# A shared feed-forward in 11 full chunks, rows of x by accumulating fp32 transposes, and one zero fill on ScalarE's queue

## The diff under test

The shared blocks become 384 columns wide, the last one 256, so that all 11 chunks have 128 columns; `PIECES` lists the chunks of each pair of blocks, 24 in the first pair and 20 in the second, where there were 24 and 24. The buffers of the weights grow by 64 columns. The rows of `x` are made by two fp32 transposes that accumulate in the same PSUM bank, in place of two fp32r matmuls with an identity. `rows` is filled with zeros once, by seven DMAs that ScalarE issues before its loop over the halves. To make room, `xin` takes the place of a part of `h_hi`, so SyncE waits for a part of the first pair before it loads rows, and ScalarE waits for the experts' last stores ahead of the second pair. The combines are spread over the pieces of the second pair.

```diff
-    SB = I_SH // I
+    HC = (I + P - 1) // P
+    IW = HC * P
+    WIDTHS = [min(IW, I_SH - n * IW) for n in range(-(-I_SH // IW))]
+    SB = len(WIDTHS)
...
-    ZTILES = -(-(SLOTS + 1) // (BH - 1))
-    ROWS = ZTILES * (BH - 1) * P
+    ZFILLS = 7
+    ZTILES = -(-(SLOTS + 1) // ZFILLS)
+    ROWS = ZTILES * ZFILLS * P
...
-    CH = UNITS * HC
+    PIECES = [[(l, c) for l in range(UNITS) for c in range(WIDTHS[2 * which + l // NG] // P)] for which in range(2)]
+    CHT = sum(len(pieces) for pieces in PIECES)
...
-    COMBINE_AT = 2 * HC
+    COMBINE_AT = [2 * HC + t * (len(PIECES[1]) - 2 * HC) // NT for t in range(NT)]
...
-                    sp.dma_start(rows_z[:, bass.ds(i, 1), :, :].rearrange("p i n t -> p (i n) t"),
-                                 zeros[:, :].unsqueeze(1).to_broadcast([P, ZTILES * T // P, P])).then_inc(zero_in, 16)
...
+                sp.wait_ge(y_done, 1 + YT * SPAIRS * half + TPG * (UNITS - 1))
+                sp.sem_inc(passed[3], 1)
                 for n in range(3):
                     load_rows(n)
...
-            def gate_up(n, l, j, g):
-                for c in range(HC):
-                    i = l * HC + c
-                    m = P if c < HC - 1 else TAIL
-                    for banks, off, done, free in ((G_BANK, 0, g_done, si_done), (U_BANK, I, u_done, mu_done)):
-                        pe.wait_ge(free, 1 + CH * n + max(i - 1, 0))
-                        o = banks[i % 2][0:m, :]
+            def gate_up(which, before, l, j, g):
+                for i, (_, c) in [(i, piece) for i, piece in enumerate(PIECES[which]) if piece[0] == l]:
+                    for banks, off, done, free in ((G_BANK, 0, g_done, si_done), (U_BANK, IW, u_done, mu_done)):
+                        pe.wait_ge(free, 1 + before + max(i - 1, 0))
                         for k in range(KT):
-                            cols = slice(off + c * P, off + c * P + m)
+                            cols = slice(off + c * P, off + (c + 1) * P)
                             toks = slice(g * GRP, (g + 1) * GRP)
+                            o = banks[i % 2][:, :]
...
-                    for c in range(HC):
-                        kr = P if c < HC - 1 else TAIL
+                    for c in range(len(pieces)):
...
-                        nc.tensor.matmul(o, xt_hi[:, k, cols], ident_r[:, :], start=True, stop=False)
-                        last = nc.tensor.matmul(o, xt_lo[:, k, cols], ident_r[:, :], start=False, stop=True)
+                        nc.tensor.matmul(o, xt_hi[:, k, cols].bitcast(F32), ident[:, :], start=True, stop=False, is_transpose=True)
+                        last = nc.tensor.matmul(o, xt_lo[:, k, cols].bitcast(F32), ident[:, :], start=False, stop=True,
+                                                is_transpose=True)
...
+            act.wait_ge(zero_z, 1)
+            for i in range(ZFILLS):
+                act.dma_start(rows_z[:, i:i + 1, :, :].rearrange("p i a t -> p (i a) t"),
+                              zeros[:, :].unsqueeze(1).to_broadcast([P, ZTILES * T // P, P])).then_inc(zero_in, 16)
             with act.Fori(0, HALVES) as half:
...
+                act.wait_ge(ye_out, 16 + 16 * first_tile(act, E))
+                act.sem_inc(passed[4], 1)
+                pair(1, lambda j: (1, LATE * half + E - 1 + j))
```

More of the change, by code:

```diff
@@ L71, in adaln_ffn @@
     GU_AT = [{3 * HC: 1, (NG + 2) * HC: 2}, {1: 1}]
-    DN_AT = [{2 * HC - 1: 0, (NG + 1) * HC: 1}, {(NG + 1) * HC: 1}]
-    COMBINE_AT = 2 * HC
+    DN_AT = [{2 * HC - 1: 0, PIECES[0].index((NG + 1, 0)): 1}, {PIECES[1].index((NG + 1, 0)): 1}]
+    COMBINE_AT = [2 * HC + t * (len(PIECES[1]) - 2 * HC) // NT for t in range(NT)]
     RT = DK ** -0.25
-    assert HALVES == 2 and I_SH == 4 * I and E % 2 == 0 and DK == 32 and BPAIRS == NG and UPB == DC == 2
+    assert HALVES == 2 and SB == 4 and I_SH % P == 0 and E % 2 == 0 and DK == 32 and BPAIRS == NG and UPB == DC == 2
     ctx = ExitStack()
@@ L130, in adaln_ffn @@
             ctxT = sb(att, "ctxT", [P, DC, T])
+            zeros = sb(att, "zeros", [P, P])
         with ExitStack() as ffn:
@@ L161, in adaln_ffn @@
             with ExitStack() as shared:
-                hid = sb(shared, "hid", [P, 2, GRP])
                 h_hi = sb(shared, "h_hi", [P, 2, HC, GRP], F32R)
                 h_lo = sb(shared, "h_lo", [P, 2, HC, GRP], F32R)
+                hid = sb(shared, "hid", [P, 2, GRP])
+            xin = sb(ffn, "xin", [P, T])
             xe_hi, xe_lo = sb(ffn, "xe_hi", [P, KT, P], F32R), sb(ffn, "xe_lo", [P, KT, P], F32R)
@@ L170, in adaln_ffn @@
             dn_hi, dn_lo = [dn_hi0, dn_hi1], [dn_lo0, dn_lo1]
+            with ExitStack() as between:
+                sb(between, "between", [P, 4 * HC * GRP + GRP - (T + 2 * KT * P + I + 2 * HC * P + 2 * HC * T)])
+                ye = sb(between, "ye", [P, T])
         rows = nc.dram_tensor("rows", [ROWS, T], F32, kind="Internal").ap()
-        rows_z = rows.rearrange("(i p s) (a t) -> p i (s a) t", i=BH - 1, p=P, t=P)
+        rows_z = rows.rearrange("(i p s) (a t) -> p i (s a) t", i=ZFILLS, p=P, t=P)
         bank = [ctx.enter_context(nc.psum_tensor(f"bank{i}", [P, 512], F32)) for i in range(8)]
@@ L266, in _ @@
             load_x(0, 0)
-            sp.wait_ge(zero_z, 1)
             with sp.Fori(0, HALVES) as half:
@@ L279, in moves, with load_block @@
                     load_mask(half * BH + i + 1)
-                    sp.dma_start(rows_z[:, bass.ds(i, 1), :, :].rearrange("p i n t -> p (i n) t"),
-                                 zeros[:, :].unsqueeze(1).to_broadcast([P, ZTILES * T // P, P])).then_inc(zero_in, 16)
                 with sp.Fori(0, BH - 1) as i:
                     moves(i)
-                def load_block(blk, gate_src, up_src, down_src):
+                def load_block(blk, gate_src, up_src, down_src, width):
                     sp.wait_ge(gu_lo_ok, 1 + blk)
-                    sp.dma_start(raw_gu[:, :, 0:I], gate_src).then_inc(gu_in[0], 16)
-                    sp.dma_start(raw_gu[:, :, I:2 * I], up_src).then_inc(gu_in[0], 16)
+                    sp.dma_start(raw_gu[:, :, 0:width], gate_src).then_inc(gu_in[0], 16)
+                    sp.dma_start(raw_gu[:, :, width:2 * width], up_src).then_inc(gu_in[0], 16)
                     sp.wait_ge(pad_ok, half + 1)
                     sp.sem_inc(passed[3], 1)
-                    load_down(blk, down_src)
+                    load_down(blk, down_src, width - (HC - 1) * P)
                 with sp.Fori(0, 2) as i:
@@ L297, in _ @@
                     sp.sem_inc(passed[3], 1)
-                    load_block(half * NBLK + i, gu_sh[:, :, bass.ds(i * I, I)], gu_sh[:, :, bass.ds(i * I + I_SH, I)],
-                               ws_dn[bass.ds(i * I, I), :])
-                load_block(half * NBLK + 2, gu_ex[:, 0, :, 0:I], gu_ex[:, 0, :, I:2 * I], we_dn[0, :, :])
+                    load_block(half * NBLK + i, gu_sh[:, :, bass.ds(i * IW, IW)], gu_sh[:, :, bass.ds(i * IW + I_SH, IW)],
+                               ws_dn[bass.ds(i * IW, IW), :], IW)
+                load_block(half * NBLK + 2, gu_ex[:, 0, :, 0:I], gu_ex[:, 0, :, I:2 * I], we_dn[0, :, :], I)
                 sp.wait_ge(sent[0], 16 * TOP * DN_ROWS * (half + 1))
@@ L408, in _ @@
                 spread(UPB * b + 1)
+                pool.wait_ge(zero_in, 16 * ZFILLS)
+                pool.sem_inc(passed[2], 1)
                 pool.wait_ge(xlo_ok, 1 + DC * BH * (half + 1))
@@ L428, in _ @@
                 pool.sem_inc(passed[2], 1)
-                pool.wait_ge(zero_in, 16 * (BH - 1) * (half + 1))
-                pool.sem_inc(passed[2], 1)
                 for t in range(NT):
@@ L438, in _, with load_block @@
                             .then_inc(sent[t >= DN_ROWS], 16)
-                def load_block(blk, gate_src, up_src, down_src):
+                def load_block(blk, gate_src, up_src, down_src, width):
+                    up = I if width == I else IW
+                    rest = min(width, IW) - (width - 1) // P * P
                     pool.wait_ge(gu_lo_ok, 1 + blk)
                     pool.sem_inc(passed[2], 1)
-                    pool.dma_start(raw_gu[:, :, 0:I], gate_src).then_inc(gu_in[1], 16)
-                    pool.dma_start(raw_gu[:, :, I:2 * I], up_src).then_inc(gu_in[1], 16)
+                    pool.dma_start(raw_gu[:, :, 0:width], gate_src).then_inc(gu_in[1], 16)
+                    pool.dma_start(raw_gu[:, :, up:up + width], up_src).then_inc(gu_in[1], 16)
                     pool.wait_ge(dn_lo_ok, 1 + blk)
                     pool.sem_inc(passed[2], 1)
-                    pool.dma_start(raw_dn[:, 0:HC - 1, :],
-                                   down_src[0:(HC - 1) * P, :].rearrange("(c p) t -> p c t", p=P)).then_inc(dn_in[1], 16)
-                    pool.dma_start(raw_dn[0:TAIL, HC - 1, :], down_src[(HC - 1) * P:I, :]).then_inc(dn_in[1], 16)
+                    full = (width - rest) // P
+                    pool.dma_start(raw_dn[:, 0:full, :],
```

(151 more changed lines are left out.)

23 lines of the change are left out of this document (8 added, 15 removed).

## What the kernel has to compute

```python
def _L0_ffn_ref(hidden_states, W_router, W_sgate, Ws_gate_up, Ws_down, We_gate_up, We_down):
    H, I_MOE, I_SH, E, TOP_K = 512, 352, 1408, 8, 2
    x = hidden_states.reshape(-1, H)
    probs = jax.nn.softmax(x @ W_router.T, axis=-1)
    rw, sel = jax.lax.top_k(probs, TOP_K)
    combine = jnp.zeros((T, E)).at[jnp.arange(T)[:, None], sel].add(rw)
    sh = _silu_and_mul(x @ Ws_gate_up, I_SH) @ Ws_down
    shared_out = sh * jax.nn.sigmoid(x @ W_sgate.T)
    gu = jnp.einsum('th,ehi->eti', x, We_gate_up)
    eo = jnp.einsum('eti,eih->eth', _silu_and_mul(gu, I_MOE), We_down)
    return shared_out + jnp.einsum('eth,te->th', eo, combine)

x = x + _L0_ffn_ref(_L0_cond_ref(x, cond_2048, Wq, Wo), ...)   # _L0_cond_ref: 8-head masked attention
```

## Where the time went without the edit

| | us |
|---|---|
| median of 3 runs (lowest to highest) | 2156.7 (2156.44 to 2159.77) |
| profiled execution, its own time | 2145.26 |
| span of the profile | 2143.6 |
| TensorE matmul busy | 2035.5 (95%) |
| VectorE busy | 1127.9 (53%) |
| ScalarE busy | 935.5 (44%) |
| GpSimd busy | 365.3 (17%) |
| mean granted TensorE clock | 0.981 |

### One profiled run, no edit

How to read it: one execution, slowest core, us unless ns; L and a number is a source line. 1 busy time by engine, 2 the same in 40 slices (tenths; PEclk the granted TensorE clock), 3 DMA queues, 4 the chain that set the end, 5 groups by cost and what they waited for, 6 DMA issues and landing times.

```text
span 2143.6 us, 41750 instructions
## 1 busy us (share of the span) xinstructions
PE 2035.5 (95%) x13068; PEld 1579.2 (74%) x13069; DVE 1127.9 (53%) x2319; ACT 935.5 (44%) x2052; POOL 365.3 (17%) x459
## 2 busy tenths in 40 slices
PE   6999999999989999999969999999999899999998
PEld 3666566777779988877746566667777799887776
DVE  3877677433344456334338777774333444553443
ACT  5888787321123334211148788873211233342110
POOL 3222220150000001112132222202300000110220
PEclk8999999799999999999989999999999999999999
DMA  5111200140113335312242112002300233461222
GB/s 170 45 41 48 72 2 29 56 156 27 46 61 114 124 131 191 99 40 69 89 164 60 42 41 71 10 29 96 140 23 28 80 118 115 154 200 43 60 87 90
DMA packets 113303, 174.74 MB, mean 82 GB/s; under 512 B 6761, under 2 KB 63593, under 8 KB 113122
## 3 DMA queue, kind: packets, MB, share of 16 engines
q1 hardware_dynamic: 92226, 100.07, 14.4%
q0 software_dynamic: 20896, 72.50, 10.2%
HBM read 102.55 MB, written 69.99 MB: 80 GB/s over the span
## 4 chain that ended last, share of the span: by engine, by line
PE 85%; issue 6%; ACT 4%; DVE 3%; DVEq 1%; DMA 0%; POOL 0%; ACTq 0%; SPq 0%; POOLq 0%
PE bank L590 8%; PE bank L592 8%; PE bank L591 8%; PE bank L537 8%; PE bank L524 5%; PE bank L751 5%; PE bank L753 4%; PE bank L752 4%; PE bank L607 4%; PE bank L608 4%; PE bank L609 4%; PE bank L554 3%; PE bank L500 3%; PE bank L770 2%; PE bank L772 2%
## 5 line engine op out<-in xcount | busy, mean ns | idle before, releaser
L850 ACT ACTIVATE probs<-lneg,nmax 128x512 f32<-128x512 f32 x512 | 364.8, 718 | 61.0 <-PE bank L537 38.6
L1050 DVE CUSTOM_DVE_ANT_0 lneg<-bank,bias 128x512 f32<-128x512 f32 x512 | 325.4, 685 | 104.7 <-PE bank L524 86.4
L590 PE MATMUL bank<-xt_hi,gu_hi 128*128 128x512 f32 (+1 forms) x768 | 303.3, 395 | 0.0
L592 PE MATMUL bank<-xt_hi,gu_lo 128*128 128x512 f32 (+1 forms) x768 | 302.6, 394 | 0.0
L591 PE MATMUL bank<-xt_lo,gu_hi 128*128 128x512 f32 (+1 forms) x768 | 301.8, 393 | 0.0
L537 PEld LDWEIGHTS bank<-ident,probs 128*128 128x128 f32 x2048 | 223.2, 142 | 104.9 <-issue 75.4
L886 ACT ACTIVATE hid<-bank 128x512 f32<-128x512 f32 (+1 forms) x96 | 57.3, 597 | 547.5 <-PE bank L592 547.5
L537 PE MATMUL bank<-ident,probs 128*128 128x128 f32 x2048 | 283.7, 282 | 3.1 <-ACT pT L857 1.7
L1098 DVE TENSOR_TENSOR hid<-bank,hid 128x512 f32<-128x512 f32 (+1 forms) x96 | 66.2, 690 | 356.4 <-PE bank L592 351.9
L751 PE MATMUL bank<-gu_hi,xe_hi 128*128 128x352 f32 x584 | 195.2, 334 | 19.0 <-issue 16.1
L1058 DVE COPY pT<-bank 128x512 f32<-128x512 f32 x256 | 164.6, 685 | 57.7 <-PE bank L537 57.7
(11 more groups left out here) (162 smaller groups left out, 3291.5 us busy)
## 6 DMA issues: line engine op xcount, KB each, us to landing
rows<-zeros SPq DMA_DIRECT2D x14, 1792.0 KB, 8.4
raw_gu<-in_L_ffn_We_gate_up POOLq DMA_DIRECT2D x28, 704.0 KB, 5.9
xin<-rows SPq DMA_DIRECT2D x75, 256.0 KB, 2.6
rows<-ye SPq DMA_DIRECT2D x73, 256.0 KB, 2.0
acc<-in_x SPq DMA_DIRECT2D x9, 1024.0 KB, 8.6
out<-acc SPq DMA_DIRECT2D x8, 1024.0 KB, 4.5
raw_dn<-in_L_ffn_We_down POOLq DMA_DIRECT2D x14, 512.0 KB, 4.4
raw_gu<-in_L_ffn_Ws_gate_up SPq DMA_DIRECT2D x8, 704.0 KB, 4.9
```

What stands on the lines that cost most here:

```text
L590: nc.tensor.matmul(o, gu_hi[j][:, k, cols], xt_hi[:, k, toks], start=(k == 0), stop=False)
L592: last = nc.tensor.matmul(o, gu_lo[j][:, k, cols], xt_hi[:, k, toks], start=False, stop=(k == KT - 1))
L850: nc.scalar.activation(probs[:, r, :], lneg[:, r, :], ACT.Exp, bias=nmax[:, n:n + 1], scale=-1.0, accum_out=rsum[:, n:n + 1]).then_inc(e_d ...
L1050: nc.vector.tensor_tensor_reduce(out=lneg[:, r, :], in0=S_BANK[r][:, :], in1=bias[:, s % TC, :], scale=-1.0, scalar=BIG, op0=ALU.add, op1= ...
```

## A guess before measuring

The prediction took TensorE's matmul count to bound the kernel where the change acts. With 67 us off for matmuls, about 1 us lost at the start and nothing for the rows of x, it forecast 2089 us, range 2077 to 2104.

## Measured

Faster: a run takes 2.4% less time than it did.

The changed kernel takes 2106.76 us (median of four runs, 2103.49 to 2108.5); the kernel before takes 2158.23 us beside it. The ratio is 0.9763, 95% interval 0.9739 to 0.9788: faster, by 51.5 us. The predicted 2089 us was 18 us too low, and the time lies 3 us above the range of 2077 to 2104.

The account below looks back on a forecast made before the run.

Parts of the forecast that it names:

- 67 us off for the matmuls: Shared blocks, both halves: 11 full chunks drop 288 matmuls at 0.233 us of the span each, 67 us.
- nothing else ends TensorE's waits there: Shared blocks: only TensorE bounds them, so all 67 us saved by fewer matmuls lie on the path.
- the prediction's price: Second pair of shared blocks, second half: one matmul costs 202 / 866 = 0.233 us of the span.
- about 1 us is lost at the start: ScalarE before its first qT copy: seven DMA issues at 0.70 us, 4.9 us, against a gap of 4.31 us.
- strongest way to a slower kernel: ScalarE held at its issues while fills drain, 59 us, and transposes lowering the clock, 12 us: about 2161 us.
- I count nothing: Rows of x: at the same clock fp32 transposes take about as long as the 256 matmuls, so no gain counted.
- 12 us either way: Rows of x: up to 12 us more go if the clock stays up; 12 us come back if both halves fall.

## Afterwards

### Why the prediction was right or wrong

The direction was right and its time too low by 18 us. Three terms of the sum differ from what the runs show, and the largest two have opposite signs. The terms as stated (67 us off for the matmuls, about 1 us on at the start) also come to 2091 us from the 2156.7 us of the kernel before, and not to the 2089 us that was predicted.

**Main cause of the gain: fewer matmuls in the shared feed-forward.** The prediction counted 288 matmuls fewer at 0.233 us of the span each, 67 us, all on the path. With the rest alike (rows of `x` transposed in fp32, fills on SyncE; the moved buffers and the spread combines go with the chunks), cutting the shared width into 11 full chunks took the kernel from 2131.75 to 2070.52 us, 61.2 us. The count was right and the price nearly so; the claim that nothing else ends TensorE's waits there was not. For a second pair, which loses 144 matmuls, the prediction's price gives 33.5 us. In the first half, where the profiles of both kernels show a clock of 1.00, the second pair gained 29.8 us (201.4 to 171.6), because TensorE stands idle for 5.2 us in it where it stood 1.6. (The same pair of the second half shows 31.5 us, but there the longer kernel ran a stretch at a lower clock.) The first pairs, with as many matmuls as before, gain 1.8 us each (201.3 to 199.5 us): full chunks go a little faster than the narrow ones, though a single one's duration, 394 against 393 ns, does not show it. The four pairs together gain 65 us in these two profiles, and the stages between them took 4 us longer, for which no run shows a reason.

The new idle time, 3.6 us, ends with VectorE's `acc`, and weight loads wait for it too: in one second pair TensorE's queue waited for `acc` 9 times (4 matmuls and 5 weight loads, 11.0 us added up), against once, 2.0 us, before. One such place in the last pair of the changed kernel:

```profile
2069.79 1.53 DVE L1244 SCALAR_TENSOR_TENSOR acc<-got,cw,acc 128x512 f32<-128x512 f32 x2
2071.24 1.40 DVE L1127 SCALAR_TENSOR_TENSOR acc<-bank,gate,acc 128x512 f32<-128x512 f32 x2
...
2072.04 0.50 PE L612 MATMUL bank<-dn_hi,h_hi 128*128 128x512 f32 x1 [0.80 <-DVE acc L1127]
```

With two chunks and not three to a group of 512 tokens, six down matmuls and not nine stand for 128 tokens, 1.4 us and not 2.1, so VectorE's combine of 1.53 us just ahead of the first accumulate now outlasts them. Three of the four waits of TensorE in that pair are in groups of two chunks; the fourth follows two combines in a row (2.98 us). That this order is what delays it is read from the trace; another spread of the combines was not tried.

**The step that failed worst: "about 1 us is lost at the start".** The prediction took seven DMA issues at the 0.70 us that SyncE had needed for one, and set 4.9 us against a gap of 4.31 us that ScalarE has before its first copy. It cost 36 us. One issue did take 0.68 us on ScalarE, but six in a row behind it took 42.54 us, and the first scores began at 65.87 us in place of 27.58. With the fills put back on SyncE, one for each batch and 14 in place of 7, the kernel took 2070.52 us where the changed one took 2106.76, and the scores began at 28.38 us. With the seven fills left on ScalarE but in packets of 2 KB and not of 512 B, the six held it for 27.0 us and the kernel took 2093.48 us. The price came from a queue that got one fill after each batch, and so says nothing of seven in a row. The prediction did name the mechanism, in its strongest way to a slower kernel (ScalarE held while 59 us of fills drain), but gave a slower kernel a chance of only 0.03 and left the hold out of its sum and its range; the hold was 42.5 us. The waits of the changed kernel from 0 to 90 us say it in two rows (who waited, for what, us in total, times, longest):

```profile
ACT L835 <- issue: 42.9, 1, 42.9
...
PE bank L507 <- ACT qT L835: 40.3, 1, 40.3
```

The Trainium skill, page "DMA: Bandwidth & Descriptors", section "Issuing engines are not separate DMA queues", says that starting DMAs from several engines saves only the time a sequencer needs to start one, "which is usually small relative to the DMA itself". The first issue agrees, 0.68 us against a landing after 14 us or more; the six behind it do not, at 42.54 us about as long as the transfers (12.85 MB at 306 GB/s, 42 us), and the measurement decides.

**The other failed step: "I count nothing" for the rows of `x`.** The prediction compared the fp32r matmuls and the fp32 transposes at the full clock, where they do cost the same (128 in about 15 us; the stage from the router to the first shared matmul took 28.69 us with the one and 28.43 us with the other), and treated the clock of 0.50 in one half as something the change had no hold on. With the transposes as its only change the kernel before went from 2162.32 to 2131.75 us; added to the kernel that has the new chunks, the fills on SyncE and the fp32r matmuls (2097.6 us) they took 27.1 us off. They keep the clock at 1.00 (2.4 GHz), 14.8 us for the stretch in each half, while the fp32r matmuls ran at 0.50 (1.2 GHz), and in the second half at a mean of 0.53, in the profiled execution of that kernel, 27 and 26 us. The prediction allowed 12 us either way because the one execution in its profile had one fall; that execution, 2145.26 us, was itself 13 us below the median of 2158.23, a sign that the usual execution has another loss that this trace does not show.

Before the clock fell TensorE had hardly been idle: in the first half of the profile before it was busy for 10.57 of the 11.5 us up to 391.5 us, at a mean clock of 0.98, and ran 16 of the fp32r matmuls at 1.00 first. The same place with transposes shows no fall in either half of four profiles. What in the fp32r matmuls lets the clock fall, and why not in every half, no run shows. The Trainium skill, page "TensorE: Matmul & The Clock Gate", section "Part 4: PE-mode transpose", says that the full clock does not engage for transposes. By that rule the new stretches would have run at the half level; the rows show them at 1.00 throughout, and the measurement decides.

The three, taken one after the other, lead from the kernel before to the changed one: 2158.23 - 26.5 (transposes) - 61.2 (chunks) + 36.2 (fills on ScalarE) = 2106.7 us. This closes by construction, as each term is the difference of two measured medians, and the first and the last term join runs of two sittings (beside the transposes alone the kernel before took 2162.32 us, which makes that term 30.6 us). The profiles check the last term by themselves: the first scores came 38.3 us later, which agrees within about 2 us. Against the prediction the kernel lost 35 us more at the start and gained 6 us less by the matmuls, and it gained some 26 us by the transposes where nothing was counted; that these cancelled in part is luck, and is why the prediction was only 18 us off.

### What to carry to other kernels

The price of one DMA issue, here 0.7 us, need not hold for several large transfers in a row, here about 6 us each from the third on. Such a row is better spread over the work, or put on an engine that has nothing else to do in that time, than on the engine whose first result the whole pipeline awaits. When the profiled execution is clearly faster or slower than the timed median, look for what comes and goes between executions, such as a stretch at half clock, and ask whether the change touches the instructions in it. After cutting TensorE's work per group, look at what the other engines do per group and not only at their share of busy time.

### What the runs showed of the hardware that was not expected

- Fp32r matmuls with 128 moving columns let the granted clock fall to 0.50 although TensorE was busy throughout (27.00 of 27.00 us), not in every half (1.00 in the second half of the profile before); fp32 transposes of the same operands, accumulating in PSUM, kept it at 1.00 (14.46 of 14.80 us) in both halves of four profiles.
- Seven fills of 1792 KB issued one after the other held the issuing engine for 42.54 us after the first; with packets of 2 KB in place of 512 B for 27.00 us, with two issues and not one let go in about 0.7 us each, and the rate of the DMA engines between 20 and 50 us rose from 306 to 409 GB/s.
- A pair with the same number of matmuls went 1.8 us faster (201.3 to 199.5 us) with chunks of 128 in place of 128, 128 and 96.
